# Layer-norm statistics taken by accumulating ScalarE passes, in three of the four loops that need them

### What does this kernel compute?

```python
def _layernorm(x, axis=-1, eps=1e-5):
    m = jnp.mean(x, axis=axis, keepdims=True)
    v = jnp.var(x, axis=axis, keepdims=True)
    return (x - m) / jnp.sqrt(v + eps)
...
        z = jnp.einsum('btd,ed->bte', x, W)
        m = _gated_scan(lam, z)
        h = z + jnp.einsum('btdk,k->btd', m, eta)
        mu = jnp.mean(h, axis=-1, keepdims=True)
        var = jnp.mean(jnp.square(h - mu), axis=-1, keepdims=True)
        return gamma * (h - mu) * jax.lax.rsqrt(var + LN_EPS) + beta
...
        x = fwht(x * SU_ug) / SCALE
        x_up = x @ W_up.T * (Wscale_ug[:INTER] * SCALE)
        x_gate = x @ W_gate.T * (Wscale_ug[INTER:] * SCALE)
        x = jax.nn.silu(x_gate) * x_up
        x = fwht(x * SU_dp) / SCALE
        x = x @ W_down.T * (Wscale_dp * SCALE)
...
    x = x + _L0_attn_ref(_layernorm(x, axis=-1), L0_attn_W, L0_attn_lam_logit, L0_attn_eta, L0_attn_gamma, L0_attn_beta)
    x = x + _L0_ffn_ref(_layernorm(x, axis=-1), L0_ffn_SU_ug, L0_ffn_SU_dp, L0_ffn_Wscale_ug, L0_ffn_Wscale_dp, L0_ffn_W_up, L0_ffn_W_gate, L0_ffn_W_down)
```

### What does the change do?

A helper takes both sums on ACT, each with one pass over the whole tile that also accumulates along the row; the written values go to a scratch tile. The statistics alternate between two halves of `statc`. The loop that normalises and transposes the own tiles keeps the old form.

```diff
-        statc = sb("statc", [128, 8], F32)
+        statc = sb("statc", [128, 16], F32)
...
+        def emit_stats(src_tile_fn, sink_fn, sp, extra_dv_wait=None):
+            AC.emit(lambda ac: ac.activation(sink_fn(), src_tile_fn(), AF.Identity,
+                                             accum_out=statc[:, sp:sp + 1]))
+            AC.wait(AC, AC.n)
+            mss = AC.emit(lambda ac: ac.activation(sink_fn(), src_tile_fn(), AF.Square,
+                                                   accum_out=statc[:, sp + 2:sp + 3]))
+            DV.wait(AC, mss)
+            if extra_dv_wait is not None:
+                DV.wait(*extra_dv_wait)
+            DV.emit(lambda dv: dv.tensor_scalar_mul(statc[:, sp + 1:sp + 2],
+                                                    statc[:, sp:sp + 1], -1.0 / D))
+            DV.emit(lambda dv: dv.tensor_scalar_mul(statc[:, sp + 3:sp + 4],
+                                                    statc[:, sp + 2:sp + 3], 1.0 / D))
+            DV.wait(DV, DV.n)
+            DV.emit(lambda dv: dv.tensor_mul(statc[:, sp + 5:sp + 6],
+                                             statc[:, sp + 1:sp + 2], statc[:, sp + 1:sp + 2]))
+            DV.wait(DV, DV.n)
+            mvar = DV.emit(lambda dv: dv.tensor_sub(statc[:, sp + 3:sp + 4],
+                                                    statc[:, sp + 3:sp + 4], statc[:, sp + 5:sp + 6]))
+            AC.wait(DV, mvar)
+            AC.emit(lambda ac: ac.activation(statc[:, sp + 4:sp + 5], statc[:, sp + 3:sp + 4],
+                                             AF.Ln, bias=consts[:, 0:1]))
+            AC.wait(AC, AC.n)
+            mrs = AC.emit(lambda ac: ac.activation(statc[:, sp + 4:sp + 5], statc[:, sp + 4:sp + 5],
+                                                   AF.Exp, scale=consts[:, 2:3]))
+            return mvar, mrs
...
-            DV.wait(SYG[b], m_ld)
-            DV.wait(DV, m_coefs)
+            sp = 8 * (jp % 2)
+            AC.wait(SYG[b], m_ld)
+            if jp >= 2:
+                AC.wait(DV, m_prep_dv[jp - 2])
+                AC.wait(AC, m_prep_ac[jp - 2])
+            mvar, mrs = emit_stats(lambda b=b: G[b][:, :], lambda: zbf[:, :], sp,
+                                   extra_dv_wait=(DV, m_coefs) if jp == 0 else None)
+            DV.wait(AC, mrs)
             if jp >= 1:
                 DV.wait(AC, m_prep_ac[jp - 1])
-            DV.emit(lambda dv, b=b: dv.reduce_sum(statc[:, 0:1], G[b][:, :], axis=AX.X))
-            DV.wait(DV, DV.n)
-            mneg = DV.emit(lambda dv: dv.tensor_scalar_mul(statc[:, 1:2], statc[:, 0:1], -1.0 / D))
-            AC.wait(DV, DV.n)
-            msq = AC.emit(lambda ac, b=b: ac.activation(G2h[:, :], G[b][:, 0:1024], AF.Square))
-            DV.wait(AC, msq)
-            mr0 = DV.emit(lambda dv: dv.reduce_sum(statc[:, 2:3], G2h[:, :], axis=AX.X))
-            AC.wait(DV, mr0)
-            msq2 = AC.emit(lambda ac, b=b: ac.activation(G2h[:, :], G[b][:, 1024:2048], AF.Square))
-            DV.wait(AC, msq2)
-            DV.emit(lambda dv: dv.reduce_sum(statc[:, 6:7], G2h[:, :], axis=AX.X))
...
-            DV.wait(DV, m_hev)
...
+            sp = 8 * (j % 2)
+            AC.wait(DV, m_hev)
+            if j >= 2:
+                AC.wait(DV, m_x2dv[j - 2])
+            mvar, mrs = emit_stats(lambda: hb[:, :], lambda: Hh[0][:, :], sp)
...
-            DV.wait(SYG[b], mld)
+            AC.wait(SYG[b], mld)
             if j < 2:
-                DV.wait(DV, m_a1z_end["dv"])
...
+                AC.wait(DV, m_a1z_end["dv"])
+            sp = 8 * (j % 2)
+            if j >= 2:
+                AC.wait(DV, m_b0_norm[j - 2])
+            mvar, mrs = emit_stats(lambda b=b: G[b][:, :], lambda: zbf[:, :], sp)
```

More of the change, by code:

```diff
@@ L393, in build_nc @@
                 DV.wait(PE, m_prep_pe[jp - 2])
-            DV.emit(lambda dv: dv.tensor_scalar(
-                w4f[:, :], w4f[:, :], statc[:, 4:5], None, ALU.mult))
+            DV.emit(lambda dv, sp=sp: dv.tensor_scalar(
+                w4f[:, :], w4f[:, :], statc[:, sp + 4:sp + 5], None, ALU.mult))
             DV.wait(DV, DV.n)
@@ L402, in build_nc @@
                 AC.wait(PE, m_prep_pe[jp - 2])
-            mcast = AC.emit(lambda ac, b=b: ac.activation(
-                Hh[b][:, :], G[b][:, :], AF.Identity, bias=statc[:, 1:2]))
+            mcast = AC.emit(lambda ac, b=b, sp=sp: ac.activation(
+                Hh[b][:, :], G[b][:, :], AF.Identity, bias=statc[:, sp + 1:sp + 2]))
             m_prep_ac.append(mcast)
@@ L663, in build_nc @@
             DV.wait(AC, mrs)
-            DV.emit(lambda dv: dv.tensor_scalar(
-                hb[:, :], hb[:, :], statc[:, 1:2], statc[:, 4:5], ALU.add, ALU.mult))
+            DV.emit(lambda dv, sp=sp: dv.tensor_scalar(
+                hb[:, :], hb[:, :], statc[:, sp + 1:sp + 2], statc[:, sp + 4:sp + 5],
+                ALU.add, ALU.mult))
             DV.wait(DV, DV.n)
@@ L767, in build_nc @@
             for hx in range(2):
-                DV.emit(lambda dv, b=b, hx=hx: dv.tensor_scalar(
+                DV.emit(lambda dv, b=b, hx=hx, sp=sp: dv.tensor_scalar(
                     G2h[:, :], G[b][:, hx * 1024:(hx + 1) * 1024],
-                    statc[:, 1:2], statc[:, 4:5], ALU.add, ALU.mult))
+                    statc[:, sp + 1:sp + 2], statc[:, sp + 4:sp + 5], ALU.add, ALU.mult))
                 DV.wait(DV, DV.n)
```

### What did one profiled run look like?

How to read it: one execution, slowest core, us unless ns; L and a number is a source line. 1 busy time by engine, 2 the same in 40 slices (tenths; PEclk the granted TensorE clock), 3 DMA queues, 4 the chain that set the end, 5 groups by cost and what they waited for, 6 DMA issues and landing times.

```text
span 8112.8 us, 49290 instructions; the slowest of 8 cores (8080.6 to 8112.8 us)
## 1 busy us (share of the span) xinstructions
PE 3468.8 (43%) x16291; PEld 1497.2 (18%) x16291; DVE 2484.7 (31%) x2871; ACT 1149.7 (14%) x1883; POOL 160.9 (2%) x310
## 2 busy tenths in 40 slices
PE   0000000001255521499999999701113525536363
PEld 0000000000111110144444444200001212212121
DVE  0114444444444456411111111066543111111211
ACT  0013333333411112300000000201110000000000
POOL 1000000000000000000000000000000000000000
PEclk9999999999567655599999999855556767768686
DMA  9996222221111111111111111221123444343333
GB/s 110 119 128 131 83 83 83 82 80 67 73 47 44 50 52 42 37 55 57 60 56 57 60 57 56 65 83 37 46 83 102 106 100 119 94 123 105 92 104 93
DMA packets 354486, 632.96 MB, mean 78 GB/s; under 512 B 40314, under 2 KB 270270, under 8 KB 329662
## 3 DMA queue, kind: packets, MB, share of 16 engines
q1 hardware_dynamic: 312448, 520.73, 19.8%
q0 software_dynamic: 41792, 109.08, 10.8%
HBM read 638.05 MB, written 167.77 MB: 99 GB/s over the span
## 4 chain that ended last, share of the span: by engine, by line
PE 38%; DVE 24%; DMA 11%; ACT 11%; another core or an unknown queue 6%; issue 6%; SPq 3%; POOL 1%; DVEq 1%; ACTq 0%; POOLq 0%
PE pd L1054 11%; PE pu L882 11%; PE pg L889 11%; DMA wdsl<-wdnT 5%; DVE statc L360 3%; DMA ep<-x_dram 3%; ACT H L403 3%; DVE vq L971 3%; DVE btmp L969 3%; PE pz L580 2%; DVE statc L370 2%; DVE statc L366 2%; ACT G2h L368 1%; ACT G2h L364 1%
## 5 line engine op out<-in xcount | busy, mean ns | idle before, releaser
L1054 PE MATMUL pd<-wdsl,v2sl 128*128 128x512 bf16 x4096 | 921.4, 389 | 912.1 <-DMA wdsl<-wdnT 524.0
L882 PE MATMUL pu<-uT_s,wslab 128*128 128x512 bf16 x4096 | 906.6, 379 | 0.8 <-ACT uT_s L831 0.8
L889 PE MATMUL pg<-uT_s,gslab 128*128 128x512 bf16 x4096 | 904.9, 379 | 0.0
L412 PE MATMUL pp<-w4b,H 128*128 128x4 bf16 x1792 | 63.4, 166 | 1607.1 <-ACT H L403 1607.1
L1054 PEld LDWEIGHTS pd<-wdsl,v2sl 128*128 128x128 bf16 x4096 | 408.0, 100 | 1426.6 <-issue 967.2
L904 DVE SCALAR_TENSOR_TENSOR vtmp<-pu,wsupT,silb 128x1024 f32<-128x1024 f32 x128 | 164.3, 1283 | 1550.6 <-ACT silb L898 1550.6
L1062 DVE TENSOR_TENSOR acc<-acc,pd 128x512 f32<-128x512 f32 x256 | 175.9, 687 | 1318.1 <-PE pd L1054 1318.1
L882 PEld LDWEIGHTS pu<-uT_s,wslab 128*128 128x128 bf16 x4096 | 400.8, 98 | 485.9 <-issue 3.5
L889 PEld LDWEIGHTS pg<-uT_s,gslab 128*128 128x128 bf16 x4096 | 401.0, 98 | 483.0
L949 PE MATMUL pq<-vq,h_s 128*128 128x512 bf16 x256 | 136.8, 585 | 683.1 <-DMA vq<-v_dram 641.2
L580 PE MATMUL pz<-wzT_s,xlnT_s 128*128 128x512 bf16 x1024 | 300.6, 466 | 236.6 <-DVE carry_bf L628 236.6
(11 more groups left out here) (158 smaller groups left out, 2409.0 us busy)
## 6 DMA issues: line engine op xcount, KB each, us to landing
v2sl<-v_dram SPq DMA_DIRECT2D x256, 512.0 KB, 15.7
G<-xfull SPq DMA_DIRECT2D x112, 1024.0 KB, 5.0
wup_bf<-wupT POOLq DMA_DIRECT2D x16, 2048.0 KB, 164.4
wgate_bf<-wgateT POOLq DMA_DIRECT2D x16, 2048.0 KB, 478.8
G<-xown SPq DMA_DIRECT2D x32, 1024.0 KB, 6.3
wslab<-wup_bf SPq DMA_DIRECT2D x512, 64.0 KB, 2.0
gslab<-wgate_bf SPq DMA_DIRECT2D x512, 64.0 KB, 2.0
v_dram<-vchB SPq DMA_DIRECT2D x64, 512.0 KB, 2.6
```

Of the source, the lines that this page charges most:

```text
L882: last = pe.matmul(pu[par][:, s * 512:(s + 1) * 512], wslab[w % 2][:, c * 256 + jj * 128: c * 256 + (jj + 1) * 128], uT_s[:, c * T + hh * ...
L889: last = pe.matmul(pg[par][:, s * 512:(s + 1) * 512], gslab[w % 2][:, c * 256 + jj * 128: c * 256 + (jj + 1) * 128], uT_s[:, c * T + hh * ...
L1054: last = pe.matmul(pd[par][:, :], v2sl[:, jj * T + tch * 128: jj * T + (tch + 1) * 128], wdsl[:, jj * 512:(jj + 1) * 512], start=(jj == 0) ...
```

### How fast was the old version?

| what | us |
|---|---|
| time, median of 2 runs | 8166.81 (8138.68 to 8194.93) |
| the profiled execution | 8114.54 |
| its span on the slowest core | 8112.8 |
| DVE busy | 2484.7 (31%) |
| ACT busy | 1149.7 (14%) |
| PE (TensorE matmul) busy | 3468.8 (43%) |
| prep loop | about 343 to 1978 |
| scan loop | about 2235 to 2925 |
| second layer norm and butterfly | about 2925 to 3385 |

### Faster or slower?

Run time went down by 5.6%.

| | before | after |
|---|---|---|
| executions compared, us | 8131.41 to 8194.93 (7 of 10 runs) | 7684.76, 7686.00, 7692.81 (of 11 runs) |
| ratio of these, 95% interval | | 0.9439 (0.9401 to 0.9476) |
| the profiled execution, us | 8114.54 | 7692.81 |
| its span on the slowest core, us | 8112.8 | 7691.2 |

The median of all 11 executions after is 7920.98 us, because in 8 of them one die showed a lower granted clock; these, and 3 slow ones of the 10 before, are left out of every comparison here. The ratio of 0.9439 is a gain of about 8145.58 (the median before) x 0.0561 = 457 us (427 to 488).

The account below looks back on a forecast made before the run. The prediction took a serial chain of DVE and ACT steps to set the time where the change acts. Gains of 320 (prep loop), 78 (own tiles) and 8 us (third place) made about 400, giving 7755 us, between 7690 and 7815.

Parts of the forecast that it names:

- one tile's serial chain: Prep loop over 112 earlier tiles: alternating DVE and ACT steps set the 12.73 us period; statistics fall from 8.43 to 5.05 us.
- The term that failed is the prep loop's: Prep loop: 2.8 to 3.4 us gained per tile over 103 tiles, 290 to 350 us, say 320; 9 load-bound tiles nearly nothing.
- The cost of accumulating: Prep loop's two ACT passes: if each adds one operation of 0.29 us, the gain per tile is 2.8 instead of 3.4 us.
- The length of a pass: Prep loop: a full-width ACT pass is shaped like the cast, 2.00 us, so two with hops take 4.2 us.
- A hop between engines that vanished: Prep loop: hops were counted within the 4.2 us of two ACT passes; no gain at the cast was claimed.
- The scan loop: Loop over the core's own tiles: ACT starts at once, 11.1 us become about 5.9; 4.6 to 5.2 gained 16 times, about 78.
- The butterfly and the change to it: Third place of the statistics: ACT does 16 transposed copies first, then as much work as before; under 1 us a tile, 8 in all.
- The base: Whole kernel: a gain of about 400 us was set against a forecast time of 7755 us, without stating the starting time.
- The way to a slower time: Accumulation halves an ACT pass's rate: each statistic 9.1 us instead of 8.43, prep loop loses 70, about 8200 us; slower: chance 0.01.

### Why was the prediction right in kind and low in size?

**The cause was right: one tile's serial chain set the prep loop.** The forecast said that ScalarE and VectorE alternating in five long steps held each tile's statistics, and that two passes on one engine would shorten them. This is shown. The prep loop's period fell from 12.73 to 9.21 us and the loop itself, on core 2, from 1621.4 to 1264.6 us, which is 357 of that core's gain of 437 us. With the new statistics in the prep loop alone the loop took 1268.6 us, and the mean span of the cores fell by 351 us. With no accumulation at all, but one full-width square beside VectorE's first sum, the period was 9.77 us and 298 us were gained while VectorE stayed busy for 2444.6 us (2484.7 before). The length of the alternating chain was the main cost, not the sums or VectorE's load. Taking both sums in accumulating passes on ScalarE shortened it by the last 0.56 us per tile.

**The time was forecast too high.** The forecast was a gain of about 400 us, with the likeliest time at 7755 us in a range of 7690 to 7815; the executions compared took 7684.76 to 7692.81 us, at and just under its lower end, and the ratio makes the gain 457 us (427 to 488). The term that failed is the prep loop's: 320 us were forecast and 356 came in the mean of the cores, above even the best case of 350. The steps that were mis-sized are these.

- **The cost of accumulating, the step that failed most.** The forecast set up to 0.29 us beside each pass, the time of a short ScalarE row, and took 320 us as the middle of 290 (with this cost) and 350 (without). That middle is 30 us short of the case without. The read of an accumulator lasts 0.19 us, but starts before its pass ends; with the accumulators left out of the prep loop the second pass started 1.98 instead of 2.08 us after the first, so 0.10 us of each counts.
- **The length of a pass.** The forecast took 2.00 us from the cast of the tile, which has a per-row bias; the new passes have none and take 1.89 to 1.91. The Trainium skill, page "ScalarE: Activation LUTs", section "What ACT_TABLE_LOAD costs", states that a per-row pointer operand adds about 93 ns, and that without one a pass takes 186 ns + 0.833 ns per column, by which 2048 columns are an estimated 1.89 us; the trace agrees on the pass, with a median of 1894 ns for the first one, and puts the operand somewhat higher, as the cast took 2003 ns, 109 more. So the shorter passes gave back what the accumulators cost: from the first pass to the logarithm 5.02 us were measured, where the forecast had 5.05 without that cost and 5.63 with it.
- **A hop between engines that vanished.** After the cast, VectorE started 2.10 us behind the cast's start; ScalarE's own next pass starts 1.91 us behind it. The forecast kept this hop. Together the tile gained 8.43 - 5.02 = 3.41 us in the statistics and 0.19 us by the hop, and lost 0.08 between the logarithm and the cast (2.20 to 2.28): 3.52 us, where 2.8 to 3.4 were forecast. The prep loop's 357 us are 101 such tiles; in the trace after, 12 of the 112 tiles waited for their load, 9 before.
- **The scan loop: right in mechanism, but not all of it arrived.** The forecast was a start of the statistics ahead of the update of the carry, 4.6 to 5.2 us per tile and 78 us in all. From hb's copy to its scaling 11.1 us became 5.97, so 5.1 per tile and 82 us over the 16 tiles, on every core. With the start put back behind the carry, this part took 31 us more on every core, and the loop's mean rose from 590.3 to 618.9 us. Between the first and the last z matmul only 64 us were gained in the mean: 5 of the 82 belong to the last tile and fall behind that matmul, and some 13 were lost in longer waits for the store of hb (on core 2 74.3 us became 92.4) and for the second half's matmuls (core 4 showed a granted clock of 0.69 instead of 0.72). The forecast took both waits as unchanged. Whether the change lengthened them or executions differ so anyway is not shown by one trace of each kernel.
- **The butterfly and the change to it.** The forecast was 8 us for the loop with the second layer norm; the trace of core 2 shows 12 in the loop and 11 from the last z matmul to the first normalised tile. Of these 11 about 5 are the last scan tile's, and 6 are the first tile of the next loop, where ScalarE had no transposed copies to do ahead of the statistics.
- **The base.** The forecast time lies 412 us below 8166.81, the median before that was known then, though its terms add up to 320 + 78 + 8 = 406. The seven executions of before in the comparison took 8131.41 to 8194.93, with a mean of 8145, which is 22 us lower.

The mean of the three executions after, 7688, is 67 us below the forecast. The base gives 22 of them, the prep loop 36 and the butterfly with the change to it 14 (22 us in the mean of the cores, instead of 8); the scan loop takes 14 back and the surplus in the forecast's subtraction 6. The 15 us that remain lie within the interval of the measured gain.

**The way to a slower time did not occur.** It was that accumulation halves a pass's rate; passes took 1.89 to 1.91 us, less than the cast's 2.00.

**What stays open.** The untouched down stage took 1796 us in the mean of the cores in the one trace of before (1788 to 1804) and 1813 in the one after (1793 to 1833). In one execution with the change in the prep loop alone, a core at a granted clock of 0.72 took 1863.1 us for it and one at 0.75 took 1801.8. The trace of before comes from an execution of 8114.54 us, faster than all that were compared, so it may understate the stage. The mean spans argue against a loss caused by the change, but a loss of some 20 us can't be excluded.

### What carries over to other kernels?

When two engines take turns on one tile, add up the chain from one start to the same start in the next tile, and count the steps that wait for the other engine; the busy shares don't show this cost (31% for VectorE and 14% for ScalarE here). Here one full-width square beside the other engine's sum, in place of two halves in turn, got 298 of the prep loop's 357 us before any accumulating pass. A shorter step on the chain is worth its full time only while the other steps keep theirs: in the scan loop 82 us were saved, and longer waits for a store and for matmuls took some 13 of them back. Price a new operation by a row with the same operands: a per-row bias was worth 0.11 us in 2.00.

### What did the runs show of the hardware that was not expected?

- Reading a ScalarE accumulator is an instruction of its own (0.19 us), and it overlaps the tail of its pass; only 0.10 us of it lay on the chain.
- The same 1 MB store of hb took 4.8 us from issue to landing in the median before and 5.9 after on core 2, 4.7 and 6.2 on core 3, and 4.7 both times on core 1. Why it grew on some cores was not tried.
- In the scan loop the same matmuls on one core took 318 us at a granted clock of 0.72 and 341 at 0.69.
- Within one execution and with the same code, the down stage differed by up to 61 us from core to core, with a granted clock of 0.72 against 0.75 at the two ends.
